# Graph network of four layers: rotated attention sums, running sums added later, fill written early

## The chip, the cores and the metric

One core of a Trainium2 chip runs the whole program in one launch. The metric is device time in microseconds (us), from the first to the last instruction and what lies around them; lower is better. The kernel before was run three times, with a median of 6104.66 us (6093.04 to 6111.84).

## The reference

3125 nodes and 53125 edges. A node has 64 scalars and 32 vectors of three (160 numbers), an edge has a source and a destination node. Four layers stand one after the other, each with a residual sum and a layer norm over the 160 numbers. Cut to what matters:

```python
# layer 0: message from the destination's row, summed over the source
w   = relu(edge_attr_64 @ W_fc1) @ W_fc2
agg = segment_sum(products(w, (x @ W_nl)[dst], unit(edge_attr_3)), src) / 32
# layers 1 and 3: message from the source's row, summed over the destination
w   = silu(edge_scalars @ fcW1) @ fcW2
agg = segment_sum(products(w, (x @ W1)[src], edge_attr_4), dst)
# layer 2: attention over the edges of a destination
a   = logits(x_n @ Ws_src [src] + x_n @ Ws_dst [dst], edge_attr_16, edge_attr_4)   # 4 heads
ex  = exp(a - segment_max(a, dst)[dst])
out = segment_sum(ex / segment_sum(ex, dst)[dst] * h, dst)
# after each layer
x = layernorm(x + layer(x))
```

## The kernel before, in words

The edges are sorted by node tiles of 128 nodes, once by source and once by destination, into two tables in memory (`sorted_s`, 69 numbers a row, and `sorted_d`, 32 numbers a row). Each tile gets whole halves of a slot; a slot is 512 edges (4 chunks of 128 rows, `G`), and there are 116 slots. The stages of `program` (L1999) follow one another, with a barrier between any two:

- `prepare` (L100): constants, keys, unit vectors. VectorE fills two SBUF tiles (L160 to L164), SyncE stores them over both tables (L136, 16 DMAs) so that rows without an edge hold harmless values, then stores the key rows (L140, L141) and waits for all of it (L143).
- `weights` (L1938): SyncE loads 34 small tensors (L1964 to L1974), VectorE scales them (L1987).
- `count_nodes` (L207): 52 turns of 8 chunks of edges. For each of the two keys (k = 0 source, 1 destination) VectorE writes a one-hot of the tile (`hist_hi`, L200) and of the lane within the tile (`hist_lo`, L202), and TensorE multiplies them (L255) into a histogram. There is one buffer of each for each key, so the next one-hot waits until the matmuls of the last turn have used it (L279). A tail of small steps makes the slots of each tile.
- `place_edges` (L338): the same one-hots again (L200, L202), a transposed one-hot of the tile (`hot_t`, L457), a running count (L442, L424, L444), and the rank of an edge (L473, L481). GpSimd scatters each chunk into its table with an indirect DMA (L525), 832 in all.
- `edge_layer` (L573), for layers 0, 1 and 3: SyncE loads the rows of a slot, GpSimd gathers the node rows with 4 indirect DMAs (L653), ScalarE scales them (L677), TensorE makes the radial weights (L721 or L718, L731), VectorE forms the messages (`product`, L760) and TensorE sums them over the slot with a one-hot (`back`, L741) into two banks, one for each half. `carry` (L829, its operation L836) adds the running sum of the tile from the half before, and SyncE stores every half (L631). `turns` (L556) writes the order out by hand: at turn j each engine works on a fixed neighbour of slot j. `carry(j - 1, 0)` and `carry(j - 1, 1)` stand inside `product(j)` (L795 and L801 for layer 0, L810 and L815 for the others).
- `attention_edges` (L1263), `segment_max` (L1655), then `attention_sums` (L1765): a loop over pairs of slots with two buffers of everything. SyncE loads value, logit and best (L1804); `lead` (L1842) forms the difference and the one-hot, ScalarE the exponential (L1826), `weigh` (L1856) the weighted values, TensorE the sums (L1835), and `carry` (L1866) copies a row number (L1874) and adds the running sum (L1879). GpSimd scatters each half with an indirect DMA into a table of nodes (L1813), in which only the last half of a tile is within bounds.
- `node_stage` (L857), after each layer: GpSimd gathers the last half of each of 25 tiles (L940); for layer 2 SyncE loads the table of nodes in 5 groups (L917), `divide` (L1123) divides by the sums of a group, then matmuls, norm and the next layer's table.

Of the kernel before, what the change touches and what calls it, by code (L numbers as in the profile page):

```python
# [13 lines left out]
P = 128  # L14
# [19 lines left out]
PAIRS = SLOTS // 2  # L34
FAR = 1 << 20
# [31 lines left out]
def settle(eng, passed):  # L67


    eng.sem_inc(passed, 1)  # L70
# [29 lines left out]
def prepare(nc, d, s):  # L100

    with signals(nc) as signal, ExitStack() as ctx:
        def sb(name, shape, dt=F32):
# [12 lines left out]
        fill = [sb(f"fill{k}", [P, G * SLOTS // 8, (WS, WD)[k]]) for k in range(2)]  # L116
# [4 lines left out]
               for n in ("iota_done", "keys_in", "consts_in", "filled", "made", "rows_made", "stored", "vec3_in", "squared", "rooted")}  # L121
# [3 lines left out]
        def _(sp):  # L125
# [5 lines left out]
            sp.wait_ge(sem["filled"], 5)  # L131
            stores = 0
            for k, table in enumerate((d.sorted_s, d.sorted_d)):
                view = table.rearrange("(a p r) w -> a p (r w)", a=8, p=P)
                for a in range(8):
                    sp.dma_start(view[a], fill[k][:, :, :].rearrange("p r w -> p (r w)")).then_inc(sem["stored"], 16)  # L136
                    stores += 1
            sp.wait_ge(sem["rows_made"], 4)
            for k in range(2):
                sp.dma_start(d.keyrow[k].rearrange("(r x) -> r x", x=512), krow[k][:, :]).then_inc(sem["stored"], 16)  # L140
                sp.dma_start(d.hirow[k].rearrange("(r x) -> r x", x=512), hrow[k][:, :]).then_inc(sem["stored"], 16)  # L141
                stores += 2
            sp.wait_ge(sem["stored"], 16 * stores)  # L143

        @block.gpsimd
        def _(pool):
            pool.iota(diff[:, :], [[1, P]], base=0, channel_multiplier=-1).then_inc(sem["iota_done"], 1)
            pool.iota(lane[:, :], [[1, P]], base=0, channel_multiplier=0).then_inc(sem["iota_done"], 1)
            pool.iota(part[:, :], [[0, 1]], base=0, channel_multiplier=1).then_inc(sem["iota_done"], 1)

        @block.scalar
        def _(act):
            act.wait_ge(sem["squared"], 1)
            act.activation(norm[:, :], norm2[:, :], ACT.Sqrt).then_inc(sem["rooted"], 1)

        @block.vector
        def _(dve):
            made = Steps(dve, sem["made"])
            for k in range(2):
                dve.memset(fill[k][:, :, :], 1.0).then_inc(sem["filled"], 1)  # L160
            dve.wait_ge(sem["filled"], 2)
            dve.memset(fill[0][:, :, 1], 0.0).then_inc(sem["filled"], 1)
            dve.memset(fill[1][:, :, 1], 0.0).then_inc(sem["filled"], 1)
            dve.memset(fill[1][:, :, 30], 0.0).then_inc(sem["filled"], 1)  # L164
# [2005 lines left out]
```

## Time and profile before

| what | us |
|---|---|
| median of 3 runs | 6104.66 |
| lowest and highest run | 6093.04, 6111.84 |
| the profiled execution, its own time | 6079.03 |
| span of its instructions | 6077.3 |
| busy in the span: TensorE, VectorE, GpSimd, ScalarE | 4681.1, 4551.3, 3875.9, 2665.3 |
| mean granted TensorE clock (share of 2.4 GHz) | 0.932 |

No engine is busy in more than 77% of the span, but the stages differ: each has its own limit, and since a barrier stands between any two, what a stage saves comes off the whole. A profile's line is read as: start and length in us, engine (PE is TensorE, PEld its weight loads, DVE VectorE, ACT ScalarE, POOL GpSimd, SPq the DMA issues of SyncE), line of the kernel, operation, written tile<-read tiles, and in brackets the idle time of the engine before it with what ended it.

### The profile page before, as it was taken

To read this page: it belongs to the slowest core of one execution; us is meant where nothing else is said; L and a number is where in the kernel's file an instruction comes from. 1 tells how busy PE (TensorE), PEld (TensorE's weight loads), DVE (VectorE), ACT (ScalarE), POOL (GpSimd) and SP (SyncE) were. 2 spreads that over 40 slices of the span, in tenths; PEclk is the share of its full clock that TensorE was granted. 3 is DMA by queue.
4 is the path that set the end of the run, shared out by engine and by line. 5 is a ranking of instruction groups with operands and counts; after the bars stand their busy time and mean duration, and the time that the engine had idled before them with its cause. 6 is when DMAs were issued, how large, how long until landed. Compare 5 with 4: busy or idle time off the path is not lost. (4 is left out here: it accounts for less than half of the span.)

```text
span 6077.3 us, 113414 instructions
## 1 busy us (share of the span) xinstructions
PE 4681.1 (77%) x25383; PEld 3419.6 (56%) x25383; DVE 4551.3 (75%) x14625; ACT 2665.3 (44%) x8541; POOL 3875.9 (64%) x3467
## 2 busy tenths in 40 slices
PE   2776666664888878888769999999999566678886
PEld 1544444442444436555458888888888455555555
DVE  5966666662888876999758777777777566689995
ACT  0021111113777754333237777777777222233332
POOL 0177777774555543777528888888887166467773
PEclk9999999999999998999879999999999655599998
DMA  4133333332555563555613332333234244345554
GB/s 193 36 95 94 93 92 89 92 94 78 146 149 147 147 133 88 148 150 150 119 56 82 84 85 83 83 85 83 83 83 84 59 94 91 78 124 150 148 150 84
DMA packets 671560, 638.50 MB, mean 105 GB/s; under 512 B 339686, under 2 KB 589574, under 8 KB 670326
## 3 DMA queue, kind: packets, MB, share of 16 engines
q1 hardware_dynamic: 517558, 407.56, 21.9%
q0 software_dynamic: 153920, 229.97, 17.7%
q8 instruction: 36, 0.59, 0.0%
q14 instruction: 46, 0.38, 0.0%
HBM read 387.92 MB, written 266.52 MB: 108 GB/s over the span
## 5 line engine op out<-in xcount | busy, mean ns | idle before, releaser
L653 POOL DMA_INDIRECT l_nodes<-table,l_pay x1392 | 1381.9, 993 | 812.7 <-issue 276.4
L741 PE MATMUL pair<-l_msg,l_hot 128*128 128x384 f32 (+1 forms) x2784 | 1079.8, 532 | 341.3 <-DVE l_msg L820 211.9
L677 ACT ACTIVATE l_scaled<-l_nodes,l_pay 128x160 f32<-128x160 f32 x2320 | 777.7, 415 | 753.3 <-DMA l_nodes<-table,l_pay 647.4
L1376 POOL DMA_INDIRECT att_there<-table2s,att_pay x464 | 792.0, 1707 | 267.8 <-issue 155.7
L741 PEld LDWEIGHTS pair<-l_msg,l_hot 128*128 128x128 f32 x2784 | 511.0, 193 | 750.9 <-issue 574.2
L444 PE MATMUL pair<-now,place_hot_t 26*128 26x128 f32 x1664 | 658.2, 497 | 0.0
L525 POOL DMA_INDIRECT sorted_s<-place_pay,sorted_row x416 | 416.6, 1001 | 312.5 <-issue 312.5
L424 ACT ACTIVATE now<-pair 26x128 f32<-26x128 f32 x832 | 222.1, 267 | 897.1 <-PE pair L442 896.5
L525 POOL DMA_INDIRECT sorted_d<-place_pay,sorted_row x416 | 478.2, 1150 | 126.8 <-issue 126.8
L1376 POOL DMA_INDIRECT att_here<-table2d,att_pay x464 | 452.6, 975 | 141.4 <-issue 141.4
L836 DVE SCALAR_TENSOR_TENSOR l_acc<-l_acc,keep,pair 128x384 f32<-128x384 f32 (+1 forms) x696 | 445.9, 641 | 124.5 <-PE pair L741 124.1
L442 PE MATMUL pair<-place_lo,place_hi 128*26 128x128 bf16 x832 | 234.1, 281 | 337.7 <-DVE place_picked L481 279.5
L444 PEld LDWEIGHTS pair<-now,place_hot_t 26*128 26x128 f32 x1664 | 413.0, 306 | 95.9
L1813 POOL DMA_INDIRECT agg<-sum_acc,sum_out_row x232 | 281.6, 1214 | 285.0 <-DVE sum_acc L1879 247.1
L1835 PE MATMUL pair<-sum_msg,sum_hot 128*128 128x164 f32 x928 | 294.9, 499 | 183.1 <-DVE sum_msg L1861 183.1
L442 PEld LDWEIGHTS pair<-place_lo,place_hi 128*26 128x26 bf16 x832 | 81.5, 98 | 529.8 <-issue 528.6
L1835 PEld LDWEIGHTS pair<-sum_msg,sum_hot 128*128 128x128 f32 x928 | 247.6, 329 | 230.1 <-issue 170.9
L1531 PE MATMUL pair<-w_second_v,att_m_t 128*128 128x32 f32 x2784 | 376.9, 272 | 0.0
L1531 PEld LDWEIGHTS pair<-w_second_v,att_m_t 128*128 128x128 f32 x2784 | 350.8, 193 | 0.0
L731 PE MATMUL pair<-w_paths,l_hid 64*128 64x192 f32 (+1 forms) x2784 | 337.4, 361 | 1.3 <-DVE l_hid L826 1.3
L777 DVE TENSOR_SCALAR l_hot<-lane,l_pay 128x128 f32<-128x128 f32 x1392 | 308.0, 286 | 0.0
L1608 DVE TENSOR_TENSOR att_spread_a<-att_vec_a,att_late 128x384 f32<-128x384 f32 x116 | 64.8, 558 | 314.7 <-ACT att_sig L1406 314.5
(342 smaller groups left out, 11463.7 us busy)
## 6 DMA issues: line engine op xcount, KB each, us to landing
agg<-l_acc SPq DMA_DIRECT2D x464, 192.0 KB
agg<-l_acc SPq DMA_DIRECT2D x232, 240.0 KB
krow<-keyrow SPq DMA_DIRECT2D x104, 512.0 KB, 5.9
value<-att_value SPq DMA_DIRECT2D x116, 320.0 KB
sum_value<-value SPq DMA_DIRECT2D x116, 320.0 KB
l_nodes<-table,l_pay POOLq DMA_INDIRECT x1392
sorted_s<-fill SPq DMA_DIRECT2D x8, 2001.0 KB
l_pay<-sorted_s SPq DMA_DIRECT2D x116, 138.0 KB
```

The source lines that it names most:

```text
L442: pe.matmul(count[k], hot_hi[k][u][:, c, :], hot_lo[k][u][:, c, :], start=False, stop=False, skip_group_check=True).then_inc(sem["count_ad ...
L444: pe.matmul(look[k][c // 4][:, c % 4 * P:(c % 4 + 1) * P], hot_t[k][u][:, c * P:(c + 1) * P], now[k][c % 2][:, :], start=True, stop=True, ...
L525: pool.indirect_dma_start(out=table, out_offset=bass.IndirectOffsetOnAxis(ap=row[k][u][:, c:c + 1], axis=0), in_=pay[k][u][:, c, :], in_of ...
L653: pool.indirect_dma_start(out=nodes[b][:, g, :], out_offset=None, in_=table, in_offset=bass.IndirectOffsetOnAxis(ap=pay[b][:, g, 1:2].bitc ...
L677: act.activation(scaled[j.mod(2)][:, g, i, :], nodes[b][:, g, :], ACT.Copy, scale=y).then_inc(scaled_made, 1)
L731: mm = pe.matmul(w_ps[j.mod(2)][:, g, 0:nw], hid[j.mod(2)][h * CS:(h + 1) * CS, m * P:(m + 1) * P], w2[h * CS:(h + 1) * CS, :], start=True ...
L741: mm = pe.matmul(sum_ps[g // 2], hot[j.mod(2)][:, g, :], msg[j.mod(2)][:, g, :], start=(g % 2 == 0), stop=(g % 2 == 1))
L777: st.did(dve.tensor_scalar(hot[h][:, g, :], lane, pay[b][:, g, 0:1], None, ALU.is_equal))
L836: dve.scalar_tensor_tensor(acc[at][:, :], acc[(at + 3) % 4][:, :], s.keep[k][:, col], sum_ps[h], ALU.mult, ALU.add).then_inc(acc_made, 1)
L1376: pool.indirect_dma_start(out=rows[:, g, :], out_offset=None, in_=table, in_offset=bass.IndirectOffsetOnAxis(ap=pay[j.mod(4)][:, g, at:at ...
L1531: mm = pe.matmul(heads[:, :, 16 + 8 * i:24 + 8 * i], mt[:, P * (i + 1):P * (i + 2)], wt["second_v"], start=True, stop=True, skip_group_che ...
L1835: mm = pe.matmul(sum_ps[2 * b + g // 2], hot[b][:, g, :], msg[b][:, g, :], start=(g % 2 == 0), stop=(g % 2 == 1))
```

## The change

- `prepare`: GpSimd makes the fill tiles, now kept beyond this stage; their 16 stores move to the SyncE of `count_nodes`, and GpSimd waits for them ahead of the first scatter in `place_edges`. ScalarE issues the 34 weight loads at the end of `prepare`; `weights` (now only the scaling) follows `count_nodes`.
- `count_nodes`: two buffers of the tile one-hots, two of the destination's lane one-hot. For the source key the lane one-hot is one constant tile with lane 0 set, so that the source edges are counted by tile alone.
- `place_edges`: the same for the source key, which is ranked by tile alone. Within a tile the source edges stand in order of arrival, not by node.
- `edge_layer`: both `carry` calls move later inside `product`.
- `attention_sums`: written with `turns`, four buffers of everything, no row numbers; ScalarE issues the stores of all 232 halves into a table like those of the other layers, and `node_stage` 2 gathers the last halves by indirect DMA. Three small operations for the row numbers at the end of `count_nodes` go (L332, L333, L335).
- The four radial products of a slot in `attention_edges` (L1476) are as they were.

```diff
 prepare
-            sp.wait_ge(sem["filled"], 5)
-            for k, table in enumerate((d.sorted_s, d.sorted_d)):      # 16 stores, moved to count_nodes
...
+            for k in range(2):
+                pool.memset(s.fill[k][:, :, :], 1.0).then_inc(sem["filled"], 1)
...
             act.activation(norm[:, :], norm2[:, :], ACT.Sqrt).then_inc(sem["rooted"], 1)
+            load_weights(act, d, s, w)
 onehots
     a = dve.tensor_tensor(hot_hi[:, :, :], ...
+    if k == 0:
+        return (a,)
 count_nodes
-            with pe.Fori(0, TURNS) as t:
-                for k in range(2):
-                    pe.wait_ge(sem[f"hot{k}"], (t + 1) * 2)
+            with pe.Fori(0, TURNS // 2) as t:
+                for u in range(2):
+                    for k in range(2):
+                        pe.wait_ge(sem[f"hot{k}"], (2 * t + u + 1) * (1, 2)[k])
...
+                    if again:
+                        dve.wait_ge(sem[f"used{k}"], 2 * t + u - 1)
+                    for ins in onehots(dve, s, hot_hi[k][u], hot_lo[k][u * k], k, 2 * t + u):
 place_edges
-                    sp.dma_start(krow[k][u][:, :], d.keyrow[k][at].partition_broadcast(P)).then_inc(...)
+                    row_of = (d.hirow[0], d.keyrow[1])[k]
+                    sp.dma_start(krow[k][u][:, :], row_of[at].partition_broadcast(P)).then_inc(...)
...
+            pool.wait_ge(s.fill_stored, 16 * 16)
 edge_layer, product
-                if cross and (j - 1).real():
-                    carry(j - 1, 0)
                 past(dve, w_made, j, 2)
                 if cross:
                     st.wait(at_dot)
                     st.did(dve.tensor_tensor(msg[h][:, :, 0:CS], w[:, :, 0:CS], xs, ALU.mult))
+                    st.did(dve.tensor_tensor(vec[:, :, :, 0:CS], wide(w[:, :, CS:2 * CS]), sc[:, :, :, 0:CS], ALU.mult))
+                    if (j - 1).real():
+                        carry(j - 1, 0)
+                    st.did(dve.tensor_tensor(vec[:, :, :, CS:CS + CV], wide(w[:, :, 128:160]), xv, ALU.mult))
                     if (j - 1).real():
                         carry(j - 1, 1)
-                    st.did(... the same two products ...)
 node_stage
-            if layer == 2:
-                for g in range(GROUPS):      # 5 loads of d.agg[2]
...
-            if layer in (0, 1, 3):
+            if layer >= 0:
                 for j in range(NT):
...
-                dve.wait_ge(agg_in[g], 16)
+                dve.wait_ge(agg_in[g], 16 * GT)
 attention_sums
+            def load(j):                     # SyncE, at step j - 3
+                b = j.mod(4)
+                past(sp, weighed, j - 4)
+                settle(sp, passed)
+                past(sp, related, j - 4)
+                for src, to in zip(rows_in, (value[b], logit[b], best[b])):
+                    sp.dma_start(...).then_inc(loaded[b], 16)
+            def exp(j):                      # ScalarE, at step j - 2
+                past(act, diffed, j)
+                past(act, summed, j - 4, 2)
+                act.activation(msg[j.mod(4)][:, :, D:fw], diff[j.mod(4)][:, :, :], ACT.Exp).then_inc(exped, 1)
+            def store(j):                    # ScalarE, at step j + 1, behind exp(j + 3)
+                for h in range(2):
+                    at = bank_of(j, h)
+                    past(act, acc_made, j - 1, 2, h + 1)
+                    act.dma_start(slot(rows_out, act, j)[:, h].rearrange("a p f -> (a p) f"), acc[at][:, :]
+                                  ).then_inc(stored[at], 16)
+            def back(j):                     # TensorE, at step j
+                past(pe, weighed, j)
+                past(pe, acc_made, j - 2, 2)
+            def step(j):                     # VectorE
+                if (j + 1).real():
+                    weigh(j + 1)
+                if (j + 2).real():
+                    lead(j + 2)
+                if j.real():
+                    carry(j, 0)
+                if (j + 2).real():
+                    onehot(j + 2)
+                if j.real():
+                    carry(j, 1)
```

The order of instructions moves at three places. VectorE in the turns of `count_nodes`, before (`hist_hi` and `hist_lo` are the one-hots of tile and lane, once for each key):

```order
L200 TENSOR_TENSOR hist_hi<-hi,lane_f 128x208
L202 REGISTER_ALU
L202 TENSOR_TENSOR hist_lo<-lo,lane_f 128x1024
L200 REGISTER_ALU
L200 TENSOR_TENSOR hist_hi<-hi,lane_f 128x208
L202 REGISTER_ALU
L202 TENSOR_TENSOR hist_lo<-lo,lane_f 128x1024
L277 REGISTER_ALU
```

and now (its lines are those of the changed file):

```order
L191 TENSOR_TENSOR hist_hi<-hi,lane_f 128x208
L191 REGISTER_ALU
L191 TENSOR_TENSOR hist_hi<-hi,lane_f 128x208
L195 REGISTER_ALU
L195 TENSOR_TENSOR hist_lo<-lo,lane_f 128x1024
L191 ISA
```

One of the four one-hots of a turn, a wide one, is gone.

VectorE in a slot of layer 0, `product(j)` with `carry(j - 1, 0)` and `carry(j - 1, 1)` in it (`l_acc` is the running sum, `l_msg` the messages), before:

```order
L777 TENSOR_SCALAR l_hot<-lane,l_pay 128x128 x4
L570 REGISTER_ALU
L836 ISA
L836 SCALAR_TENSOR_TENSOR l_acc<-l_acc,keep,pair 128x480
L570 REGISTER_ALU
L58 REGISTER_ALU
L799 TENSOR_TENSOR l_msg<-pair,l_nodes 128x4x64
L836 ISA
L836 SCALAR_TENSOR_TENSOR l_acc<-l_acc,keep,pair 128x480
L802 TENSOR_TENSOR l_msg<-pair,l_scaled 128x4x3x64
L803 TENSOR_TENSOR l_msg<-pair,l_nodes 128x4x3x32
L804 TENSOR_TENSOR l_msg<-pair,l_dots 128x4x3x32
```

and now:

```order
L787 TENSOR_SCALAR l_hot<-lane,l_pay 128x128 x4
L580 REGISTER_ALU
L56 REGISTER_ALU
L807 TENSOR_TENSOR l_msg<-pair,l_nodes 128x4x64
L808 TENSOR_TENSOR l_msg<-pair,l_scaled 128x4x3x64
L580 REGISTER_ALU
L846 ISA
L846 SCALAR_TENSOR_TENSOR l_acc<-l_acc,keep,pair 128x480
L811 TENSOR_TENSOR l_msg<-pair,l_nodes 128x4x3x32
L846 ISA
L846 SCALAR_TENSOR_TENSOR l_acc<-l_acc,keep,pair 128x480
L814 TENSOR_TENSOR l_msg<-pair,l_dots 128x4x3x32
```

The first running sum now comes after two products, the second after three; before they came after none and one.

ScalarE at the head of `attention_sums`, where only the stores and the loading of the function's table are of interest, now:

```order
L1813 UNCONDITIONAL_BRANCH
L1818 ACT_TABLE_LOAD
L1818 ACTIVATE sum_msg<-sum_diff 128x4x4 x4
L1824 DMA agg<-sum_acc 128x164 x2
L1818 ACTIVATE sum_msg<-sum_diff 128x4x4
```

The table is loaded once ahead of the loop (before, once in each turn of it), and each exponential has two store issues behind it.

## Rows read from the trace of the kernel before

**Rows 1.** Stretches by stage: us, busy PE, PEld, DVE, ACT, POOL, granted clock, DMA share, GB/s.

```profile
0.26:68.00 67.74, 0.00 (x0) 0.00 (x0) 18.43 (x32) 1.83 (x2) 0.70 (x7) 1.00 0.95 388
97.00:257.40 160.40, 110.55 (x847) 81.67 (x847) 155.71 (x251) 0.00 (x0) 0.31 (x1) 1.00 0.00 0
283.10:1431.50 1148.40, 763.32 (x2436) 482.49 (x2435) 712.52 (x4022) 216.81 (x812) 894.82 (x832) 1.00 0.34 89
1480.00:2258.40 778.40, 633.66 (x2552) 334.37 (x2552) 647.86 (x1857) 586.93 (x1740) 444.95 (x464) 0.99 0.53 143
4803.20:5269.90 466.70, 294.93 (x928) 247.62 (x928) 301.16 (x929) 99.41 (x174) 281.56 (x232) 0.50 0.41 91
```

**Rows 2.** Timeline of the start: prepare and weights.

```profile
1.67 3.39 DVE L160 MEMSET fill<- 128x4002 f32 x1 [1.67 <-PEq L2163]
11.49 0.55 ACT L154 ACTIVATE norm<-norm 128x416 f32<-128x416 f32 x1 [9.45 <-DVE norm L175]
15.76 27.30 SPq L136 DMA_DIRECT2D sorted_d<-fill  x8
69.61 0.33 SPq L1973 DMA_DIRECT2D w_skip<-weight_skip  x1
85.06 0.43 SPq L1974 DMA_DIRECT2D node_attr<-node_vec  x1
89.04 0.20 DVE L1987 TENSOR_SCALAR w_out_s<-w_out_s 96x96 f32<-96x96 f32 x1 [68.12 <-DMA node_attr<-node_vec]
97.13 0.11 DVE L276 MEMSET zero_hist<- 128x64 uint32 x1 [0.98 <-PEq L89]
```

**Rows 3.** Timeline of count_nodes, VectorE and TensorE within one turn.

```profile
98.82 0.37 DVE L200 TENSOR_TENSOR hist_hi<-hi,lane_f 128x208 bf16<-128x208 f32 x1
98.96 1.03 PE L255 MATMUL pair<-hist_lo,hist_hi 128*26 128x128 bf16 x8 [1.27 <-DVE hist_lo L202]
99.11 1.22 DVE L202 TENSOR_TENSOR hist_lo<-lo,lane_f 128x1024 bf16<-128x1024 f32 x1
100.24 0.37 DVE L200 TENSOR_TENSOR hist_hi<-hi,lane_f 128x208 bf16<-128x208 f32 x1
```

**Rows 4.** Timeline of place_edges, GpSimd and VectorE in one turn.

```profile
802.44 2.91 POOL L525 DMA_INDIRECT sorted_d<-place_pay,sorted_row  x1 [0.30 <-issue]
806.93 0.97 POOL L525 DMA_INDIRECT sorted_d<-place_pay,sorted_row  x1 [0.30 <-issue]
804.42 0.73 DVE L457 TENSOR_SCALAR place_hot_t<-hrow,part_f 26x1024 f32<-26x1024 f32 x1
```

**Rows 5.** Waits in layer 0, 1600 to 2200 us: total us, times, longest.

```profile
DVE l_acc L836 <- PE pair L741: 85.8, 184, 0.7
```

**Rows 6.** Waits in layer 1, 2400 to 3000 us.

```profile
DVE l_acc L836 <- PE pair L741: 1.9, 3, 0.8
```

**Rows 7.** Timeline of attention_sums, two slots.

```profile
4999.97 2.55 PE L1835 MATMUL pair<-sum_msg,sum_hot 128*128 128x164 f32 x8 [2.16 <-DVE sum_msg L1861]
5003.13 2.55 PE L1835 MATMUL pair<-sum_msg,sum_hot 128*128 128x164 f32 x8 [0.61 <-DVE sum_msg L1861]
5005.26 1.28 ACT L1826 ACT_TABLE_LOAD   x1 [3.13 <-DVE sum_hot L1852]
5007.85 2.55 PE L1835 MATMUL pair<-sum_msg,sum_hot 128*128 128x164 f32 x8 [2.17 <-DVE sum_msg L1861]
```

**Rows 8.** Groups of instructions by line: busy us, mean ns.

```profile
L1874 DVE COPY sum_out_row<-out_row 128x1 int32 (+1 forms) x232 | 34.1, 147 | 3.3 <-DMA agg<-sum_acc,sum_out_row 1.9 <-PE pair L1835 1.4
```

**Rows 9.** Timelines of node_stage 2 (first two) and 3 (last two), their beginnings.

```profile
5272.69 3.33 SPq L917 DMA_DIRECT2D node_agg<-agg  x5
5279.06 0.41 DVE L1109 COPY node_x_t<-pair 80x256 f32<-80x256 f32 x1
...
5987.92 0.95 POOL L940 DMA_INDIRECT node_agg<-agg,last_row  x1 [25.50 <-POOLq L89]
5996.09 0.88 PE L959 MATMUL pair<-ident,node_agg 128*128 128x128 f32 x3 [12.44 <-DMA node_agg<-agg,last_row]
```

More of the change, by code:

```diff
@@ L120, in prepare @@
         sem = {n: signal(f"prep_{n}")
-               for n in ("iota_done", "keys_in", "consts_in", "filled", "made", "rows_made", "stored", "vec3_in", "squared", "rooted")}
+               for n in ("iota_done", "keys_in", "consts_in", "filled", "made", "rows_made", "vec3_in", "squared", "rooted")}
         block = ctx.enter_context(nc.Block())
@@ L239, in count_nodes, with _ @@
         block = ctx.enter_context(nc.Block())
+        @block.sync
+        def _(sp):
+            for k, table in enumerate((d.sorted_s, d.sorted_d)):
+                view = table.rearrange("(a p r) w -> a p (r w)", a=8, p=P)
+                for a in range(8):
+                    sp.dma_start(view[a], s.fill[k][:, :, :].rearrange("p r w -> p (r w)")).then_inc(s.fill_stored, 16)
         @block.gpsimd
@@ L331, in _ @@
             st.did(dve.tensor_scalar(s.tile_key[:, :], tile_of[1][:, 0:HALVES], float(P), 2.0, ALU.mult, ALU.add))
-            st.did(dve.tensor_tensor(last[:, :], tile_of[1][:, 0:HALVES], tile_of[1][:, 1:HALVES + 1], ALU.is_equal))
-            st.did(dve.tensor_scalar(big[:, :], tile_of[1][:, 0:HALVES], float(P), s.part[:, 0:1], ALU.mult, ALU.add))
             st.wait(st.n)
-            st.then(dve.scalar_tensor_tensor(s.out_row[:, :], last[:, :], float(FAR), big[:, :], ALU.mult, ALU.add))
 def place_edges(nc, d, s):
@@ L1789, in attention_sums, with slot @@
         sum_ps = [s.bank[b][:, 0:fw] for b in range(4)]
-        LEAD, MSG = 3, 1
-        flat = lambda x: x.rearrange("(j h p g) w -> j p h (g w)", h=2, p=P, g=G // 2)
+        rows_in = [x.rearrange("(j h p g) w -> j p h (g w)", h=2, p=P, g=G // 2) for x in (d.value, d.logit, d.best)]
+        rows_out = d.agg[2].rearrange("(j h p) w -> j h p w", h=2, p=P)
         block = ctx.enter_context(nc.Block())
+        def slot(x, eng, j):
+            at = j.n if j.r is None else eng.snap(j.times(1))
+            return x[bass.ds(at, 1)]
@@ new lines, in store, with step @@
+            def store(j):
[4 more added lines that the diff above has]
+                                  ).then_inc(stored[at], 16)
+            def step(j):
+                if (j + 2).real():
+                    exp(j + 2)
+                if (j - 1).real():
+                    store(j - 1)
+            turns(act, step, 2, 1)
@@ L2001, in program @@
         s = memory(nc, ctx)
-        prepare(nc, d, s)
-        wt = weights(nc, ctx, d, s)
-        count_nodes(nc, s)
-        place_edges(nc, d, s)
+        w = {n: ctx.enter_context(nc.sbuf_tensor(f"w_{n}", list(shape), F32)) for n, shape in WEIGHTS.items()}
+        with signals(nc) as signal, ExitStack() as first:
+            s.fill = [first.enter_context(nc.sbuf_tensor(f"fill{k}", [P, G * SLOTS // 8, (WS, WD)[k]], F32))
+                      for k in range(2)]
+            s.fill_stored, s.rows_stored, s.weights_in = (signal(n) for n in ("fill_stored", "rows_stored", "weights_in"))
+            prepare(nc, d, s, w)
+            count_nodes(nc, d, s)
+            wt = weights(nc, s, w)
+            place_edges(nc, d, s)
         node_stage(nc, d, s, wt, -1)
```

275 lines of the change are left out of this document (107 added, 168 removed).

## The prediction, made before the changed kernel ran

> **What bounds the kernel now.** I read the page first: no engine is busy over 77% of the span, so I cut the span at the barriers and asked each stage the change touches for its own limit (stretches by stage, then waits, then a timeline of one turn). A barrier stands between stages, so each gain or loss comes off the whole.
>
> *The start, 0 to 97 us.* Nothing computes for most of it. The 16 fill stores hold SyncE: eight of them take 27.30 us to issue [rows 2], the key rows come behind them, and the weights are issued only from 69.61 on; VectorE then scales them from 89.04 and the histogram begins at 97.13.
>
> *count_nodes.* VectorE is busy in 155.7 of 160.4 us [rows 1]: it writes a narrow one-hot, 0.29 us to the next start, and a wide one, 1.13 us, for each key [rows 3]. VectorE sets the pace, at 2 x 1.42 = 2.84 us a turn.
>
> *place_edges.* GpSimd never waits for data: a scatter takes 0.97 us, and 0.30 us lie between two [rows 4]. 832 of them at 1.27 are 1057 us, against 1148.4 from the first to the last [rows 1]. The rest is scatters that take longer: 894.8 busy us less 832 x 0.97 = 807 are 88 us. The reader is to see one scatter of 2.91 us that ends at 805.35, 0.20 us after the compare that makes the transposed one-hot (804.42 to 805.15) [rows 4].
>
> *Layer 0.* VectorE waits for TensorE ahead of the two running sums: 85.8 us in 184 times, which is 92 slots, or 0.93 us a slot [rows 5]. Its work itself is 647.9 / 116 = 5.59 us a slot, TensorE's 633.7 / 116 = 5.46, and the stage takes 778.4 [rows 1]. So the wait is a ring: the message ends, TensorE sums it, VectorE has only short work until it needs that sum. In layer 1 the same wait is 1.9 us in all [rows 6].
>
> *attention_sums.* VectorE, ScalarE and TensorE stand in one ring with two buffers. TensorE's burst lasts 2.55 us, and the bursts start 3.16 us and 4.72 us apart by turns; in the longer gap ScalarE loads its table, 1.28 us [rows 7]. The granted clock is 0.50 there, the level of 1.2 GHz [rows 1].
>
> **The change part by part.**
>
> 1. *Start.* ScalarE can issue weights from 11.49 + 0.55 = 12.0 us on. No row shows ScalarE issuing DMAs; SyncE's 34 issues stand (85.06 - 69.61) / 33 = 0.47 us apart [rows 2], so they end at 28, and with a barrier of 0.98 count_nodes begins at 29. At 1.27 us each, GpSimd's beat, it would be 56. I take SyncE's pace, the same kind of DMA. The fill on GpSimd hides below this: VectorE made the larger tile in 3.39 us [rows 2], and GpSimd has more than 20 us for both. The 16 stores now run beside count_nodes, which moves nothing else, with 100 us until the first scatter waits for them; cover gone, they would cost at most the 69.6 - 5.1 = 64 us that now lie between the larger tile and the first weight [rows 2]. The scaling with its barrier, 89.04 to 97.13, is 8.1 us and stays.
> 2. *count_nodes.* A turn becomes 0.29 + 0.29 + 1.13 = 1.71 us of VectorE. TensorE's two bursts of 1.03 [rows 3], end to end, would be 2.06; but each ends with the drain of its last matmul, and with two buffers the next burst runs into that. I take 1.75; 52 x (2.84 - 1.75) = 57 us gained, with 41 and 59 as the ends. New place_edges start: 29 + (160.4 - 57) + 8.1 = 140.5, against 257.4: **117 us gained**, with 75 and 119 as the ends.
> 3. *place_edges.* Dropping two wide one-hots shortens the way to the first scatter by 2 x 1.13 = 2 us. In the loop GpSimd is the bound, so VectorE's saving is worth nothing by itself. The compares that go with long scatters stay, but come 1.13 us earlier against a beat of 1.27. What that does to the 88 us is open: I take **5 us gained** in all, between 44 gained (half the stalls gone) and 20 lost. The long scatter ends just behind the compare [rows 4]. The Trainium skill (SBUF — State Buffer, Who interferes with whom) says that a VectorE `tensor_scalar` in a two-port mode locks GpSimd out of their shared ports, while a `tensor_tensor` with two SBUF inputs only contends with GpSimd's reads: the removed one-hot is of the second kind, so by that rule only the 2 us at the start remain, and the forecast would be 3 us higher.
> 4. *Layer 0.* Between the hots and the first running sum now lie the products that stood behind it, so the sum of the first half is ready. The wait of 0.93 us a slot should go; what is late next is VectorE itself at 5.59 us, then TensorE at 5.46. With three engines this near I leave 0.15 us of it: 116 x 0.78 = **90 us gained**; ends 108 (all gone) and 40 (more than half returns as a wait for TensorE). Stores issued later hold up nothing: the running sums still end before `product` does.
> 5. *Layers 1 and 3.* Nothing waits there for the sum, so **0**, give or take 5 each.
> 6. *attention_sums.* VectorE's work falls to (301.2 - 34.1) / 116 = 2.30 us a slot without the row copies [rows 1, 8]; TensorE's is 294.9 / 116 = 2.54 at 1.2 GHz, less at 2.4. The exponential is asked for a step earlier and the table load leaves the loop. The ring is opened by four buffers: VectorE weighs slot j+1 while TensorE sums slot j. Two store issues on ScalarE, at about 0.47 us, fit beside it. Transfers: 0.41 x 466.7 = 191 us of all 16 DMA engines now; 232 stores of 128 x 656 bytes add 19.5 MB, at layer 0's price (0.53 x 778.4 us for 143 GB/s x 778.4 = 111 MB, so 3.7 us a MB) 72 us, at this stage's own (191 us for 42.4 MB) 88: together 263 to 279, or 2.3 to 2.4 us a slot. All three floors lie between 2.3 and 2.55, so I take 2.5: 116 x 2.5 + 14 us for filling and draining = 304, **163 us gained**; ends 2.3 (281, 186 gained) and the present slot without the table load, 3.16 (381, 86 gained).
> 7. *node_stage 2.* A load of all groups becomes 25 gathers. In node_stage 3 the first group is in TensorE 8.2 us after its first gather (5987.92 to 5996.09) [rows 9]; here the second group must be there too before the first copy, 5 x 1.25 us later, and be divided (1.4): 16 us, against 6.4 now (the first load is issued at 5272.7, the first copy comes at 5279.06 [rows 9]). **10 us lost**, between 5 and 13.
>
> Sum: 117 + 5 + 90 + 163 - 10 = 365. The profiled execution took 6079.0 us (span 6077.3), 25.6 us under the median of the runs: 6079 - 365 = 5714, and in the ratio of the median to it (1.0042) **5738, say 5740 us**. About 0.3% (18 us) is what a measurement of this kernel can tell from no change.
>
> **The rivals.**
>
> - *A, the ring in attention_sums stays.* Sums wait for the weighing, that for exponentials which stand behind two stores: a slot of 3.16, 77 us less gained, 5815. For it: the 0.61 us TensorE idles even in short slots [rows 7]. Against: four buffers and a distance of two slots.
> - *B, layer 0 only swaps the wait.* TensorE at 5.46 and ScalarE at 586.9 / 116 = 5.06 [rows 1] are close; if they set a slot of the old length, the 90 us are not there: 5830. That is also the case in which the later sums do not do what they say. Against: two products now lie between the short work and the sum.
> - *C, transfers bound attention_sums.* None of the stages with compute in rows 1 keeps the DMA engines above 0.53. If that is a ceiling, 271 / 0.53 + 14 = 525, 59 lost instead of 163 gained: 5714 + 222 = 5936, with the ratio 5961. The Trainium skill (DMA: Bandwidth & Descriptors, Issuing engines are not separate DMA queues) points that way: issuing from another engine saves issue time alone, as all run on the same 16 engines. Against it as a ceiling: the share was 0.95 while the fill was stored [rows 1], though with long rows.
> - *D, slower.* ScalarE's store issue blocks when transfers back up, as SyncE's did in the fill: 27.30 / 8 = 3.4 us each [rows 2]. With two a slot ahead of each exponential, a slot is 6.8 + 0.2 = 7.0 us, the stage 826, 359 lost where 163 were to be gained: 6079 - 365 + 522 = 6236, with the ratio 6262. It decides from 2.8 us an issue on. Against: the two halves of a slot are 168 KB together, far less than one store of the fill.
>
> **How the numbers follow.** Forecast 0.67, with its own range 5680 to 5800 (place_edges and the start at their ends); A 0.13, B 0.11, C 0.06, D 0.03. The range from 5650 to 5840 takes in A and B and the gains at their upper ends; C and D, and some of the tails, are left out. All but D are faster by far more than 0.3%: faster 0.96, same 0.01, slower 0.03.
>
> **What would show it.** The first scatter some 117 us earlier, count_nodes at about 103 us with VectorE still nearly always busy; place_edges within 1100 to 1170 us from first to last scatter; layer 0 near 690 us without a VectorE wait for TensorE ahead of the running sum; attention_sums near 300 us with a DMA share of 0.85 or more; node_stage 2 at 73. It is wrong if layer 0 keeps 6.7 us a slot (778.4 / 116), or if attention_sums stays over 380 us: then the ring or the transfers are what counts.

## The result and the profile after

The changed kernel takes 5764.42 us (median of 4 runs, 5752.24 to 5778.70) beside 6098.85 of the kernel before (4 runs): a ratio of 0.945, with a 95% interval of 0.942 to 0.949. That is 24 us above the forecast of 5740. The profiled execution has a span of 5751.5 us, against 6077.3: 325.8 us gained, where 365 were forecast.

The stretches by stage of the changed kernel: us, busy PE, PEld, DVE, ACT, POOL, granted clock, DMA share, GB/s. The rows are count_nodes, place_edges from about its first scatter on, layer 0, layer 1, attention_edges, attention_sums and node_stage 2; four of them answer to [rows 1].

```profile
30.20:130.60 100.40, 62.18 (x847) 51.11 (x847) 96.28 (x197) 0.00 (x0) 0.31 (x1) 0.96 0.57 240
155.00:1307.30 1152.30, 771.37 (x2462) 487.48 (x2461) 623.65 (x4022) 218.95 (x820) 891.29 (x832) 0.50 0.34 90
1354.70:2021.90 667.20, 632.49 (x2552) 336.19 (x2552) 625.68 (x1857) 572.92 (x1740) 474.83 (x464) 0.98 0.61 167
2133.80:2774.60 640.80, 519.08 (x2436) 331.17 (x2436) 609.21 (x1741) 228.09 (x697) 465.23 (x464) 0.97 0.54 142
2915.00:4530.20 1615.20, 1499.28 (x11716) 1322.09 (x11716) 1232.14 (x3016) 1136.54 (x3945) 1254.23 (x928) 0.97 0.31 81
4575.00:4937.10 362.10, 238.15 (x928) 205.57 (x928) 253.11 (x697) 26.31 (x117) 0.00 (x0) 0.69 0.71 164
4939.40:5015.10 75.70, 51.27 (x300) 45.75 (x300) 40.67 (x150) 20.63 (x56) 24.12 (x25) 0.73 0.18 50
```

Layer 0 fell from 778.4 to 667.2 us, further than forecast; attention_sums fell only from 466.7 to 362.1, with a DMA share of 0.71 where at least 0.85 was expected. From the first instruction of each stage to that of the next, in the two profiled executions:

| part | forecast | measured |
|---|---|---|
| up to the start of place_edges | 117 gained | 258.3 to 139.5: 118.8 gained |
| place_edges, with the node stage behind it | 5 gained | 1221.8 to 1215.3: 6.5 gained |
| layer 0 | 90 gained | 781.7 to 670.5: 111.2 gained |
| layers 1 and 3 | 0 | 1299.5 to 1285.8: 13.7 gained |
| attention_edges (not touched) | 0 | 1601.6 to 1618.0: 16.3 lost |
| attention_sums | 163 gained | 469.4 to 364.4: 105.0 gained |
| node_stage 2 | 10 lost | 66.4 to 79.0: 12.6 lost |
| all else | 0 | 0.4 lost |
| sum | 365 gained | 325.9 gained |

So one term missed by 58 us, and the total came near by luck: layer 0 gave 21 more and layers 1 and 3 gave 14 that were not forecast, while attention_edges took 16 away.

The timeline of the changed kernel's start. The columns are start and length in us, then engine, line and operation.

```profile
11.50 0.41 ACTq L1949 DMA_DIRECT2D w_skip<-weight_skip  x1
28.93 0.46 ACTq L1950 DMA_DIRECT2D node_attr<-node_vec  x1
30.29 8.16 SPq L237 DMA_DIRECT2D sorted_s<-fill  x8
```

```profile
69.18 1.21 DVE L195 TENSOR_TENSOR hist_lo<-lo,lane_f 128x1024 bf16<-128x1024 f32 x1
70.31 0.64 DVE L191 TENSOR_TENSOR hist_hi<-hi,lane_f 128x208 bf16<-128x208 f32 x2
70.89 1.21 DVE L195 TENSOR_TENSOR hist_lo<-lo,lane_f 128x1024 bf16<-128x1024 f32 x1
```

ScalarE issues the weights 0.53 us apart, (28.93 - 11.50) / 33, and the fill stores go out once count_nodes has begun. A turn of the histogram is two narrow one-hots and one wide, 70.89 - 69.18 = 1.71 us, where [rows 3] give 2.84.

In layer 0 VectorE now works nearly without a gap: it is busy in 434.3 of the 440 us from 1464.8 on. The timeline of VectorE in one slot of the changed kernel (the running sum is L846 here), and the one wait that answers to [rows 5], in 530 us of the layer:

```profile
1600.49 0.41 DVE L807 TENSOR_TENSOR l_msg<-pair,l_nodes 128x256 f32<-128x256 f32 x1
1600.83 0.94 DVE L808 TENSOR_TENSOR l_msg<-pair,l_scaled 128x768 f32<-128x768 f32 x1
1601.69 0.69 DVE L846 SCALAR_TENSOR_TENSOR l_acc<-l_acc,keep,pair 128x480 f32<-128x480 f32 x1
1602.31 0.54 DVE L811 TENSOR_TENSOR l_msg<-pair,l_nodes 128x384 f32<-128x384 f32 x1
1602.78 0.69 DVE L846 SCALAR_TENSOR_TENSOR l_acc<-l_acc,keep,pair 128x480 f32<-128x480 f32 x1
...
1605.86 0.41 DVE L807 TENSOR_TENSOR l_msg<-pair,l_nodes 128x256 f32<-128x256 f32 x1
```

```profile
DVE l_acc L846 <- PE pair L751: 2.9, 2, 2.3
```

The slot is 1605.86 - 1600.49 = 5.37 us, no row of it shows an idle time, and the wait of 85.8 us is down to 2.9.

In attention_sums VectorE does wait. The timeline of the changed kernel over two slots (only the rows that the ring needs):

```profile
4736.23 0.38 DVE L1883 SCALAR_TENSOR_TENSOR sum_acc<-sum_acc,keep,pair 128x164 f32<-128x164 f32 x1 [1.98 <-PE pair L1843]
...
4737.43 0.82 DVE L1873 TENSOR_TENSOR sum_msg<-sum_value,sum_msg 128x640 f32<-128x640 f32 x1
4738.16 0.17 DVE L1857 TENSOR_TENSOR sum_diff<-sum_logit,sum_best 128x16 f32<-128x16 f32 x1
...
4738.37 0.22 ACT L1818 ACTIVATE sum_msg<-sum_diff 128x16 f32<-128x16 f32 x1 [3.94 <-DVE sum_diff L1857]
...
4738.38 3.86 PE L1843 MATMUL pair<-sum_msg,sum_hot 128*128 128x164 f32 x16 [1.71 <-DVE sum_msg L1873]
...
4738.59 0.94 ACTq L1824 DMA_DIRECT2D agg<-sum_acc  x2
...
4739.51 0.82 DVE L1873 TENSOR_TENSOR sum_msg<-sum_value,sum_msg 128x640 f32<-128x640 f32 x1
...
4742.65 0.39 DVE L1883 SCALAR_TENSOR_TENSOR sum_acc<-sum_acc,keep,pair 128x164 f32<-128x164 f32 x1 [2.16 <-PE pair L1843]
```

The sum at 4742.65 stands idle for 2.16 us, and the profile names TensorE. That cannot be: the sixteen matmuls from 4738.38 on are the bursts of the two slots weighed at 4737.43 and 4739.51, and this sum needs only the first four of them. What it also waits for is that the buffer it writes has been stored. That buffer was filled at 4736.23, two slots earlier; its store was issued at 4738.59, because ScalarE first waited for the input of an exponential (4738.16) and ran it (4738.37). From the sum at 4736.23 to that at 4742.65, two slots later, are 6.42 us; the mean slot is 3.06. Worked out from the records of the packets, over all 232 stores: 1.80 us from a sum's end to its issue, and 2.8 to 2.9 from there until the last packet of the store is done.

### The profile page after: what moved, and what is told of

It is laid out like the page before. It is cut to its first block and busy times, and to the rows that moved or that the text cites. A ratio compares the mean times of both kernels' runs of the same rounds, so it can differ in the third digit from the quotient of the medians.

```text
span 5751.5 us, 112034 instructions
## 1 busy us (share of the span) xinstructions
PE 4584.0 (80%) x25383; PEld 3361.9 (58%) x25383; DVE 4319.0 (75%) x14283; ACT 2591.5 (45%) x8484; POOL 3650.5 (63%) x3265
## 5 line engine op out<-in xcount | busy, mean ns | idle before, releaser
L663 POOL DMA_INDIRECT l_nodes<-table,l_pay x1392 | 1403.1, 1008 | 656.2 <-issue 298.6
L1381 POOL DMA_INDIRECT att_there<-table2s,att_pay x464 | 737.5, 1590 | 265.8 <-issue 155.9
L1381 POOL DMA_INDIRECT att_here<-table2d,att_pay x464 | 516.7, 1114 | 141.4 <-issue 141.4
L945 POOL DMA_INDIRECT node_agg<-agg,last_row x100 | 95.5, 955 | 568.7 <-POOLq L87 539.5
L846 DVE SCALAR_TENSOR_TENSOR l_acc<-l_acc,keep,pair 128x384 f32<-128x384 f32 (+1 forms) x696 | 441.3, 634 | 17.7 <-PE pair L751 17.6
L1843 PE MATMUL pair<-sum_msg,sum_hot 128*128 128x164 f32 x928 | 238.1, 428 | 136.2 <-DVE sum_msg L1873 135.8
L1843 PEld LDWEIGHTS pair<-sum_msg,sum_hot 128*128 128x128 f32 x928 | 205.6, 279 | 168.6 <-DVE sum_acc L1883 120.1
```

The lines of the kernel that those rows point to most:

```text
L663: pool.indirect_dma_start(out=nodes[b][:, g, :], out_offset=None, in_=table, in_offset=bass.IndirectOffsetOnAxis(ap=pay[b][:, g, 1:2].bitc ...
L846: dve.scalar_tensor_tensor(acc[at][:, :], acc[(at + 3) % 4][:, :], s.keep[k][:, col], sum_ps[h], ALU.mult, ALU.add).then_inc(acc_made, 1)
L1381: pool.indirect_dma_start(out=rows[:, g, :], out_offset=None, in_=table, in_offset=bass.IndirectOffsetOnAxis(ap=pay[j.mod(4)][:, g, at:at ...
L1843: mm = pe.matmul(sum_ps[bank_of(j, g // 2)], hot[j.mod(4)][:, g, :], msg[j.mod(4)][:, g, :], start=(g % 2 == 0), stop=(g % 2 == 1))
```

## The experiments

All are made from the changed kernel; each ratio is to the kernel before on the same chip, where the changed kernel's is 0.945.

**Eight buffers for the running sums of attention_sums.**

```diff
-            ("rel", [P, G]), ("diff", [P, G, 4]), ("hot", [P, G, P]), ("msg", [P, G, fw]), ("acc", [P, fw])))
+        acc = [ctx.enter_context(nc.sbuf_tensor(f"sum_acc{b}", [P, fw], F32)) for b in range(8)]
...
+        def acc_of(j, h):
+            return 2 * j.mod(4) + h
...
-                if (j - 2).real():
-                    dve.wait_ge(stored[at], Turn(j.n - j.mod(2), j.r).times(8))
+                if (j - 4).real():
+                    dve.wait_ge(stored[at], Turn(j.n - j.mod(4), j.r).times(4))
```

> The changed kernel with eight running-sum buffers in attention_sums instead of four, so that a sum waits for the store of four slots earlier instead of two. Theory (store ring): in the changed kernel a sum, 0.38 us, its issue 1.80 later, 2.87 until the store has landed and about 1.0 until the next sum in that buffer starts make 6.1 us for two slots, which is the slot of 3.06. With four slots of room the ring allows 1.5, and VectorE's 2.2 or TensorE's 2.1 to 2.55 us set the slot: stage 362 becomes 265 to 310, kernel 5764 becomes 5670 to 5715. Rival (transfers): the store lands late because 16 DMA engines at a share of 0.71 serve loads and stores together; more buffers only lengthen the queue, the slot stays at 2.9 or more, stage 340 or more, kernel 5740 or more.

Measured: 5640.95 us (5637.64 to 5659.76), ratio 0.928 (0.926 to 0.930); attention_sums 250.7 us, below the lower end of the theory. Its stretches (the stage, and 200 us inside it):

```profile
4574.00:4827.00 253.00, 164.51 (x928) 137.22 (x928) 243.88 (x697) 26.32 (x117) 0.00 (x0) 0.96 0.98 236
```

```profile
4600.00:4800.00 200.00, 133.75 (x761) 110.87 (x762) 199.67 (x574) 20.71 (x96) 0.00 (x0) 0.98 1.02 245
```

The ring is gone: VectorE is busy 199.67 of 200 us, and the time of the packets fills the DMA engines as well (a share of 1.02). Transfers were not what held the slot at 3.06. The clock rose with it, from 0.69 to 0.96, and in the timeline a burst of TensorE's takes 1.38 us, a slot 4692.80 - 4690.71 = 2.09:

```profile
4690.71 0.38 DVE L1888 SCALAR_TENSOR_TENSOR sum_acc<-sum_acc,keep,pair 128x164 f32<-128x164 f32 x1
...
4690.77 1.38 PE L1848 MATMUL pair<-sum_msg,sum_hot 128*128 128x164 f32 x8 [0.71 <-DVE sum_msg L1878]
...
4692.80 0.38 DVE L1888 SCALAR_TENSOR_TENSOR sum_acc<-sum_acc,keep,pair 128x164 f32<-128x164 f32 x1
```

**Store issues ahead of the exponential, four buffers.**

```diff
             def step(j):
+                if (j - 1).real():
+                    store(j - 1)
                 if (j + 2).real():
                     exp(j + 2)
-                if (j - 1).real():
-                    store(j - 1)
```

> The changed kernel with ScalarE's two store issues of a slot put ahead of the exponential of two slots later, instead of behind it; four buffers as before. Theory (store ring): the 1.80 us from a sum's end to its issue, most of it waiting for that exponential's input, fall to 0.2 to 0.5; the ring of two slots is 4.5 to 4.8, so the slot is 2.3 to 2.4 and the stage 275 to 310. Rival (transfers): the landing, not the issue, is late, and grows by what the issue gains: slot 2.9 or more, stage 340 or more. Rival (exponential): two issues of 0.94 us now stand ahead of the exponential, the weighing waits for it, slot 2.8 or more.

Measured: 5681.07 us (5667.69 to 5687.82), ratio 0.933 (0.931 to 0.935); attention_sums 281.2 us, a slot of 2.35, as the theory had it. From a sum's end to its issue there are now 0.16 us instead of 1.80, and from the issue to the last packet about 2.7, so the landing did not grow. The store's wait is still there, but short. From 4600 to 4855 us the waits have one line that names the store and one for which the profile names nothing:

```profile
DVE sum_acc L1883 <- DMA agg<-sum_acc: 11.7, 32, 0.8
...
DVE sum_acc L1883 <- issue: 8.0, 25, 0.5
```

**Two buffers.** The same edit as with eight, with `acc_of` giving h, two buffers, and a wait for the store of one slot earlier.

> The changed kernel with two running-sum buffers in attention_sums instead of four: a sum waits for the store of one slot earlier. Theory (store ring): the round trip of a store, 6.1 us with four buffers, now has one slot to run in, with fewer transfers beside it: a slot of 5.0 to 6.1 us, stage 580 to 710, kernel 5980 to 6110. Rival (the wait is set by something that only comes with four or more buffers in use, such as the queue of transfers): slot below 4.5, stage below 520.

Measured: one run of 6067.05 us; attention_sums 673.1 us, 5.8 a slot, inside the theory's bounds. Here the waits name the store itself:

```profile
DVE sum_acc L1888 <- DMA agg<-sum_acc: 314.3, 85, 4.5
```

```profile
4799.81 0.95 ACTq L1829 DMA_DIRECT2D agg<-sum_acc  x2
...
4803.05 0.39 DVE L1888 SCALAR_TENSOR_TENSOR sum_acc<-sum_acc,keep,pair 128x164 f32<-128x164 f32 x1 [3.43 <-DMA agg<-sum_acc]
```

From the issue of a store to the sum that waits for it are 3.24 us. Two, four and eight buffers give 673, 362 and 251 us: from four to two the slot nearly doubles (1.86 times), while from eight to four it grows by less, since with eight VectorE has no idle time left to take away. The DMA engines are as full then; which of the two would hold a slot below 2.09 us is not shown.

**Both cures.** Eight buffers, and the store issues first.

> Both cures at once: eight running-sum buffers, and ScalarE's store issues ahead of the exponential. Theory (either cure already takes the whole wait away): with eight buffers VectorE never waited for a store, and the DMA engines stood at a share of 0.98, so nothing is left for the earlier issue: stage 246 to 256, kernel within 20 us of the 5641 of eight buffers alone. Rival (the exponential behind two issues of together 0.94 us): weighing waits for it, stage 265 or more.

Measured: 5654.81 us (5648.42 to 5662.78), ratio 0.928 (0.924 to 0.931); attention_sums 249.6 us. The second cure adds nothing that can be measured; each of the two versions with eight buffers is faster than both kernels that this study began with.

**attention_sums of the kernel before**, its row numbers and the plain load in node_stage 2 (the diff of the change, backwards, for these parts).

> The changed kernel with attention_sums of the kernel before, its row table and the plain load in the node stage behind it. By the stages: attention_sums 466, that node stage 63, all else as in the changed kernel, 5764 + 105 - 13 = 5856 us, give or take 20. Theory (clock by chance): attention_edges, whose code no one touched, took 1615 us after the change and 1599 before, with TensorE at the lower level for some 35 us more at its two ends; then it lies anywhere from 1595 to 1620 here. Rival (the change costs it): something ahead of it causes this, and it stays within 3 us of 1615.

Measured: 5858.12 us (5853.66 to 5870.88), ratio 0.963 (0.961 to 0.965); attention_sums 467.7 us. The stage is as long again as in the kernel before. The two parts together are worth 5858.1 - 5764.4 = 93.7 us, where the table has 105.0 - 12.6 = 92.4; that the two agree so closely is chance, since the runs come from two chips and the ratios (0.963 - 0.945) would make it about 108. attention_edges took 1615.1 us, which by itself is the rival's number; other runs decide it (last section).

**Layer 0's running sums at their old places.**

```diff
+                if cross and (j - 1).real():
+                    carry(j - 1, 0)
                 past(dve, w_made, j, 2)
...
                     st.did(dve.tensor_tensor(msg[h][:, :, 0:CS], w[:, :, 0:CS], xs, ALU.mult))
+                    if (j - 1).real():
+                        carry(j - 1, 1)
                     st.did(dve.tensor_tensor(vec[:, :, :, 0:CS], wide(w[:, :, CS:2 * CS]), sc[:, :, :, 0:CS], ALU.mult))
-                    if (j - 1).real():
-                        carry(j - 1, 0)
                     st.did(dve.tensor_tensor(vec[:, :, :, CS:CS + CV], wide(w[:, :, 128:160]), xv, ALU.mult))
-                    if (j - 1).real():
-                        carry(j - 1, 1)
```

> The changed kernel with layer 0's two running sums back at their old places in the product, layers 1 and 3 as changed. Theory: the whole 111 us of layer 0 come from these places, so the stage is 778 again, with a VectorE wait of about 0.9 us a slot for TensorE ahead of the sums, and the kernel 5764 + 111 = 5875. Rival: part of it (22 us of VectorE's busy time also went) has another source, the stage is 750 to 760 and the kernel 5850.

Measured: 5878.81 us (5857.21 to 5883.72), ratio 0.965 (0.963 to 0.967); layer 0 takes 782.6 us. The whole gain of layer 0 comes from these places. Among its waits, from 1600 to 2100 us, the old one is back:

```profile
DVE l_acc L846 <- PE pair L751: 70.9, 153, 0.6
```

That is 0.93 us a slot, as in [rows 5].

**The running sums of layers 1 and 3 at their old places.** Both `carry` calls go back up by one product, in the branch of these layers.

> The changed kernel with the running sums of layers 1 and 3 back at their old places. Both layers took 6 to 7 us less after the change, where nothing was forecast. Theory: that comes from the places, the stages are 646 to 650 and 644 to 648 again, the kernel is at 5778. Rival: it comes from elsewhere (TensorE's clock, the order in which rows were placed), and the stages stay within 3 us of 641 and 639.

Measured: 5765.02 us (5759.01 to 5769.39), ratio 0.946 (0.943 to 0.948); the layers take 642.2 and 639.1 us. The rival holds: the places are worth nothing here, as was forecast. What made these layers 7 and 6 us longer in the one profile of the kernel before stays open.

**One buffer for each one-hot in count_nodes**, with the constant one-hot kept.

```diff
-        hot_hi = [[sb(f"hist_hi{k}{u}", [P, OCT, HI], BF16) for u in range(2)] for k in range(2)]
+        hot_hi = [[sb(f"hist_hi{k}{u}", [P, OCT, HI], BF16) for u in range(1)] for k in range(2)]
...
-                        dve.wait_ge(sem[f"used{k}"], 2 * t + u - 1)
+                        dve.wait_ge(sem[f"used{k}"], 2 * t + u)
```

> The changed kernel with count_nodes' one-hots in one buffer each instead of two; the first key's wide one-hot stays constant. Theory (both parts were needed): TensorE's second burst, 1.03 us, now stands between two writes of the same wide one-hot, so a turn is 1.03 + 0.29 + 1.13 and a hand-over or two, 2.45 to 2.65 us instead of 1.70; count_nodes goes from 100 to 139 to 150 us and the kernel from 5764 to about 5808. Rival (the constant one-hot did it all): VectorE's 1.70 us still set the turn, count_nodes stays within 5 us of 100.

Measured: 5816.91 us (5799.19 to 5827.63), ratio 0.954 (0.951 to 0.957); count_nodes 152.4 us. Two turns of VectorE:

```profile
60.59 0.37 DVE L191 TENSOR_TENSOR hist_hi<-hi,lane_f 128x208 bf16<-128x208 f32 x1 [0.93 <-PE pair L254]
60.89 1.22 DVE L195 TENSOR_TENSOR hist_lo<-lo,lane_f 128x1024 bf16<-128x1024 f32 x1
62.02 0.37 DVE L191 TENSOR_TENSOR hist_hi<-hi,lane_f 128x208 bf16<-128x208 f32 x1
...
63.32 0.38 DVE L191 TENSOR_TENSOR hist_hi<-hi,lane_f 128x208 bf16<-128x208 f32 x1 [0.93 <-PE pair L254]
```

A turn is 63.32 - 60.59 = 2.73 us, a little over the theory's 2.65 (and the stage over its 150), with 0.93 of it waiting for TensorE's burst. The constant one-hot alone would have brought 8 of the 60 us (160.4 to 152.4); the second buffers bring the other 52, since only they let VectorE go on while TensorE uses the last ones. The second buffers without the constant one-hot were not run; VectorE was busy in 155.7 of 160.4 us before [rows 1], so by themselves they had some 5 us to give. It takes both.

**The fill stores in prepare again**, ahead of the key rows; the weights stay with ScalarE.

```diff
+            sp.wait_ge(sem["filled"], 5)
+            for k, table in enumerate((d.sorted_s, d.sorted_d)):
+                view = table.rearrange("(a p r) w -> a p (r w)", a=8, p=P)
+                for a in range(8):
+                    sp.dma_start(view[a], s.fill[k][:, :, :].rearrange("p r w -> p (r w)")).then_inc(s.fill_stored, 16)
             sp.wait_ge(sem["rows_made"], 4)
```

> The changed kernel with the sixteen fill stores issued in prepare again, ahead of the key rows, by SyncE; the weights stay with ScalarE. Theory: eight stores take 27.3 us to issue, so the key rows stand behind 55 us of them, prepare ends near 69 instead of 29.4, place_edges starts near 179 instead of 139.5 and the kernel takes 5764 + 40 = 5804. Rival (the move of the weights alone brought the start's gain, the stores run beside it anyway): place_edges starts before 150.

Measured: 5799.33 us (5787.20 to 5807.14), ratio 0.951 (0.948 to 0.953); count_nodes starts at 75.9 us, place_edges at 185.1, each 45.6 later than in the changed kernel, where the theory had 40. The key rows do stand behind the fill, but they are not alone: ScalarE's 34 weight issues now run beside it,

```profile
11.28 0.41 ACTq L1947 DMA_DIRECT2D w_skip<-weight_skip  x1
...
73.91 0.45 ACTq L1948 DMA_DIRECT2D node_attr<-node_vec  x1
```

(73.91 - 11.28) / 33 = 1.90 us apart instead of 0.53, and end at 74.4, with the last packet of the key rows at 74.6. Which of the two holds count_nodes back is not separated. So the place of the stores, with the weights beside them, is worth 45.6 of the 66.8 us by which count_nodes starts earlier. The other 21.2 are left for the weights' move to ScalarE and the making of the fill on GpSimd; 8.0 of them come back as the scaling behind count_nodes (131.5 to 139.5).

**One more wide one-hot a turn in place_edges**, which nothing reads.

```diff
+                    if k == 0:
+                        dve.tensor_tensor(spare[u][:, :, :], spread(s.lo[0][:, bass.ds((2 * t + u) * OCT, OCT)], 2, P),
+                                          spread(s.lane[:, :], 1, OCT), ALU.is_equal).then_inc(sem["hot", k, u], 1)
```

> The changed kernel with one more wide one-hot, 1.13 us of VectorE, in each of the 52 turns of place_edges; nothing reads it. Theory: GpSimd's scatters set the stage, VectorE's 59 us more are hidden, and place_edges takes 1165 to 1180 us (1168 in the changed kernel). Rival (a shared way to SBUF): each such instruction holds up a scatter by about its own length, 52 x 0.5 to 1.1 us, so the stage takes 1195 to 1225.

Measured: 5770.78 us (5761.63 to 5775.03), ratio 0.946 (0.944 to 0.948); place_edges takes 1179.5 us, just inside the theory's bounds. From the first scatter to the last it is 1154.3 us instead of 1143.4, and 81 scatters take over 1.5 us instead of 50. So 52 one-hots of 1.13 us cost 11 us: hidden for the most part, not wholly. The next section tells which instruction of VectorE's the long scatters go with.

## Why the prediction came out as it did

*Start and count_nodes: right.* 118.8 us against 117, by the steps given: weights done at 29.4 against 28, a turn of 1.71 against 1.75, count_nodes at 100.4 against 103. The cover held: the first scatter did not wait for the fill.

*place_edges: right within its bounds.* Of the 6.5 us, 1.6 come from the shorter way to the first scatter (24.9 to 23.3 us behind the stage's start) and 4.0 from the loop, whose scatters over 1.5 us fell from 65 to 50. The traces of three kernels (before, changed, and with the added one-hot) show what makes a scatter long. All 65, 50 and 81 scatters over 1.5 us overlap the compare that makes the transposed one-hot, and end 0.1 to 0.4 us behind its end, as the prediction read from one pair of rows; no scatter that overlaps none of these compares is over 1.5 us. What the scatters that overlap one take above 0.97 us each adds up to 75.9, 64.9 and 75.8 us. The change gains 11 there, of which the other scatters, longer by 0.01 us each, take back 7 without a cause that the traces show; and the 10.9 that the added one-hot costs lie there altogether. Of the added one-hot itself nothing is seen: the 36 scatters that it overlaps, with no compare beside them, took 0.97 us. The Trainium skill (SBUF — State Buffer, Who interferes with whom) says that a VectorE `tensor_scalar` in a two-port mode locks GpSimd out for its whole length, and that a `tensor_tensor` with two SBUF inputs contends with GpSimd's reads. The long scatters agree with the first, though no run shows the compare's mode; the 36 show nothing of the second. The prediction concluded from it that nothing of the loop's 3 us was to be had; 4.0 were measured, since without the one-hot the compares come at other moments.

*Layer 0: right in mechanism, short in size.* Undoing the places brings the whole 111 us back. The sum counted VectorE's idle time alone, and that fell from 778.4 - 647.9 = 130.5 to 667.2 - 625.7 = 41.5 us: 89, where 90 were forecast. The waits of the whole stage, before (first two) and now:

```profile
DVE l_acc L836 <- PE pair L741: 106.7, 222, 2.0
DVE l_sum L782 <- ACT l_scaled L677: 23.2, 6, 13.0
...
DVE l_sum L792 <- ACT l_scaled L687: 32.0, 17, 14.2
DVE l_acc L846 <- PE pair L751: 6.0, 5, 2.3
DVE l_sum L792 <- PE pair L751: 2.6, 1, 2.6
```

The wait ahead of the running sums shrank by 101, more than I had left of it, and the waits ahead of `l_sum` grew by 11, which no term had. That the two come out at 89 is luck. The term that was missing is VectorE's busy time, which I held at 647.9 / 116 = 5.59 a slot and which fell by 22.2 us, to 5.39. VectorE's instructions overlap by some 0.08 us when they stand back to back (1600.83 + 0.94 ends at 1601.77, the next starts at 1601.69), and one that has waited does not overlap with the one before it; an estimate for the 217 waits that are gone is 217 x 0.08 = 17 us. In the changed kernel a slot takes 5.37 us in the rows above.

*Layers 1 and 3: right in cause.* The places are worth nothing. The 13.7 us gained, outside the 5 each that were allowed for, have a source that stays open.

*attention_sums: the step that failed.* The prediction said that the ring is opened by four buffers. It followed value, hot and message, which went from two to four, and not the running sums, of which there were four before and are four now, one for each half and two slots deep. It gave their stores a time to issue and none to land. They had to land within two slots, and in the new order they are issued late, behind an exponential. The slot of 3.06 us, where 2.5 were forecast, is this round trip cut in two; eight buffers take the wait away, and an earlier issue takes most of it. Rival A had a time near it (381 us for the stage) with the order the wrong way round: not the exponential waits behind the stores, but the stores behind the exponential. The Trainium skill (DMA: Bandwidth & Descriptors, Anatomy of one DMA) gives a DMA that GpSimd issues a fixed cost of about 2 us, most of it until the written bytes are confirmed; an estimate from it for 84 KB is 2.2. For ScalarE's store the trace with two buffers shows 3.24 from issue to the waiting sum, so the measurement decides, and it is longer. With 0.38 for the sum and 1.80 until the issue, that is 5.4 us, measured with fewer transfers beside it (a DMA share of 0.38), and more than the two slots of 2.5 us that were forecast.

The three floors of 2.3 to 2.55 us were too high as well, which eight buffers show with 2.09 a slot: VectorE's for the reason above, TensorE's because its clock did not stay at 1.2 GHz, and that of the transfers because they came to 253.0 x 0.98 = 248 us of all 16 engines and not 263 to 279.

*Rivals B, C and D: refuted.* Layer 0 swapped only 11 us of its wait. The DMA share reached 0.98 with compute beside it, so 0.53 was no ceiling. The Trainium skill (DMA: Bandwidth & Descriptors, Issuing engines are not separate DMA queues) says that DMAs of all issuing engines run on the same 16 DMA engines and interleave. The traces agree: with eight buffers instead of four, the stores of ScalarE took about 3.2 us from issue to last packet instead of 2.8, and SyncE's loads grew too (those of `best` 3.3 instead of 2.7). And two store issues took 0.94 us, not 6.8. What D feared does occur under the fill, where ScalarE's weight issues took 1.90 us each instead of 0.53.

*node_stage 2: right.* 12.6 us lost against 10: the first copy behind the transposes comes at 4955.70, 16.3 us after the stage's start, where 16 were forecast.

## What to carry to other kernels

When a loop is given more buffers, list every tile that is written anew in each turn, with the transfer that must leave it first; the tile whose count did not change sets the next ring, and its round trip is sum, issue, landing and wake-up, not the issue alone. A floor is the pitch of an engine that works without gaps; the busy time of a stage that waits came out above it in both stages here (5.59 against 5.37 us, 2.30 against 2.09). Where a wait names an engine that had long been done, look for the store behind it, and vary the number of buffers to prove it.

## What the runs showed that was not expected

attention_edges, the same code in all twelve kernels, took 1598.7 us before, 1615.0 after, and 1600.0 to 1615.1 in the ten experiments. It is no effect of the change: with all of the changed code ahead of it, three of them took 1600.0 to 1600.5. The difference lies in the granted clock at its two ends, seen here in the first 100 and last 80 us, of the changed kernel first:

```profile
2915.00:3015.00 100.00, 70.70 (x436) 60.51 (x437) 53.02 (x129) 45.42 (x155) 77.56 (x66) 0.74 0.28 74
...
4450.00:4530.00 80.00, 74.18 (x508) 67.13 (x506) 46.15 (x116) 47.53 (x163) 16.38 (x14) 0.81 0.24 38
```

and of the one with eight buffers:

```profile
2929.00:3029.00 100.00, 71.28 (x497) 60.24 (x497) 60.37 (x145) 51.80 (x178) 77.55 (x66) 0.83 0.29 80
...
4449.00:4529.00 80.00, 71.54 (x544) 64.10 (x543) 51.53 (x127) 51.15 (x176) 21.60 (x16) 0.92 0.30 48
```

At 0.83 TensorE gets through 497 matmuls in the first 100 us, at 0.74 through 436. What decides between the two stays open. Layer 0 is spread as well, 666.2 to 682.6 us with the same code in ten of the kernels, so 15 us in one profile of such a stage prove nothing.

In attention_sums the granted clock differed from kernel to kernel: 0.50 before, 0.69 with the ring of stores, 0.90 with the store issues first, 0.96 with eight buffers, and 0.50 with two. TensorE's idle time a slot in these stages, the stretch less its busy time over 116, was 1.48, 1.07, 0.90, 0.76 and 3.3 us; no run separates which of the two moves the other. A burst fell from 2.55 to 1.38 us between 0.50 and 0.96, so the floor of 2.54 that the prediction read at the lower level was none.

The mean clock fell from 0.932 to 0.84, which is no loss of speed: in place_edges the records show 1.00 for the kernel before and 0.50 for the changed one, with the same busy time of TensorE in the stage (783.3 us) for the same matmuls. One of the two records must be wrong there; which one, the runs do not show.
